# One-hots of two sparse stages made by ScalarE instead of VectorE

## What was changed

In the row sums the one-hots of the first three windows of each turn are made by ScalarE: six Squares of (number - key), 128x128 each, into a new buffer, and then one Relu of (1 - square) over all 768 columns. The other six windows stay with VectorE. In the second gather ScalarE makes all one-hots in the same way, eight Squares and one Relu in place over 1024 columns for each half of a turn, and VectorE keeps only the copy of the indices, which now alone releases the row loads. The first gather is as before.

```diff
@@ -728,7 +728,8 @@
                  "new", "st_done", "mv_done", "sd_done", "rs_done", "normed", "total")
         (cleared, w_in, counted, keyed, ready, summed, added, picked, turned, nT_done, down, new, st_done, mv_done, sd_done,
          rs_done, normed, total) = (sem(n) for n in names)
-        ticks = sem("ticks")
+        ticks, ready0, parted = sem("ticks"), sem("ready0"), sem("parted")
+        apart = sb("apart", [P, 2 * T, P], F32)
         bound = (sh.E + NB * (2 * P - 1)) // (2 * P)
         assert all(-(-bound * (k + 1) // NB) <= R * (k + 1) for k in range(NB)) and turns == NB
         block = cx.enter_context(nc.Block())
@@ -771,7 +772,10 @@
                 for j in range(z, z + T):
                     g.wait_ge(row_in[j], 16 * i + 16)
                 if not (isinstance(i, int) and i == 0):
-                    g.wait_ge(ready, (i - 1) * (R // T) + z // T + 1)
+                    if z:
+                        g.wait_ge(ready, 2 * i - 2 + z // T)
+                    else:
+                        g.wait_ge(ready0, i)
                 tick(g, ticks)
                 base = c.base[1][:, bass.ds(R * i + z, T)].rearrange("p (t o) -> p t o", o=1).to_broadcast([P, T, 2])
                 g.tensor_tensor(krel[:, z:z + T, :], rows[:, z:z + T, :, D], base, ALU.subtract).then_inc(keyed, 1)
@@ -814,8 +818,10 @@
             t.sem_inc(new, 1)
 
             def window(i, j):
-                if j % T == 0:
-                    t.wait_ge(ready, i * (R // T) + j // T + 1)
+                if j == 0:
+                    t.wait_ge(ready0, i + 1)
+                elif j % T == 0:
+                    t.wait_ge(ready, 2 * i + j // T)
                 if j >= B:
                     t.wait_ge(added, R * i + j - B + 1)
                 elif not (isinstance(i, int) and i == 0):
@@ -869,8 +875,29 @@
                 a.activation(flat(c.xn[:, b, :]), flat(c.x[:, b, :]), ACT.Identity, bias=shift[:, 0:1],
                              scale=rs[:, 0:1]).then_inc(normed, 1)
 
+            def mark(i):
+                a.wait_ge(keyed, (R // T) * i + 1)
+                if not (isinstance(i, int) and i == 0):
+                    a.wait_ge(summed, R * i - R + T)
+                    a.wait_ge(ready0, i)
+                for t in range(T):
+                    for o in range(2):
+                        ins = a.activation(apart[:, 2 * t + o, :], c.row[:, :], ACT.Square, bias=krel[:, t, o:o + 1],
+                                           scale=-1.0)
+                ins.then_inc(parted, 1)
+                a.wait_ge(parted, i + 1)
+                a.activation(hot[:, 0:T, :, :].rearrange("p t o k -> p (t o) k"), apart[:, :, :], ACT.Relu,
+                             bias=c.ones[:, 0:1], scale=-1.0).then_inc(ready0, 1)
+
+            mark(0)
+            mark(1)
             lift(1)
-            with a.Fori(2, turns + 1) as i:
+            mark(2)
+            with a.Fori(2, turns - 1) as i:
+                lift(i)
+                norm(i - 1)
+                mark(i + 1)
+            for i in (turns - 1, turns):
                 lift(i)
                 norm(i - 1)
             norm(turns)
@@ -924,10 +951,8 @@
                 v.wait_ge(rs_done, 2 * i - 1)
                 v.scalar_tensor_tensor(shift[:, :], mv[:, 0:1], -1.0, rs[:, :], ALU.mult, ALU.mult).then_inc(rs_done, 1)
 
-            def turn(i, last=False):
+            def turn(i):
                 first = isinstance(i, int) and i == 0
-                if first:
-                    mark(i, 0)
                 if not first:
                     for j in range(R - T, R):
                         add(i - 1, j)
@@ -940,17 +965,14 @@
                 mark(i, 2 * T)
                 for j in range(T, 2 * T):
                     add(i, j)
-                if not last:
-                    mark(i + 1, 0)
                 if not first:
                     measure(i)
 
             turn(0)
             turn(1)
             turn(2)
-            with v.Fori(3, turns - 1) as i:
+            with v.Fori(3, turns) as i:
                 turn(i)
-            turn(turns - 1, last=True)
             for j in range(R - T, R):
                 add(turns - 1, j)
             finish(turns - 1)
@@ -1364,7 +1386,8 @@
         m.psK = cx.enter_context(nc.psum_tensor(f"{name}_psK", [P, 512], F32))
         m.psA = cx.enter_context(nc.psum_tensor(f"{name}_psA", [P, m.B, 512], F32))
         m.row_in = [sem(f"row_in{j}") for j in range(U)]
-        m.ready = sem("ready")
+        m.ready, m.marked, m.parted = sem("ready"), sem("marked"), sem("parted")
+        m.scalar = name == "g2"
         m.summed = sem("summed")
         m.added = sem("added")
         m.counted = sem("counted")
@@ -1389,7 +1412,7 @@
     def window(m, t, i, j):
 
         if j % m.H == 0:
-            t.wait_ge(m.ready, 2 * i + j // m.H + 1)
+            t.wait_ge(m.marked if m.scalar else m.ready, 2 * i + j // m.H + 1)
         t.wait_ge(m.row_in[j], 16 * i + 16)
         if not (isinstance(i, int) and i == 0 and j < m.B):
             t.wait_ge(m.added, U * i + j - m.B + 1)
@@ -1405,6 +1428,29 @@
         key = c.krel[:, w].rearrange("p (h o) -> p h o", o=1).to_broadcast([P, H, P])
         row = m.psK[:, 0:P].rearrange("p (o k) -> p o k", o=1).to_broadcast([P, H, P])
         v.tensor_tensor(m.hot[:, H * h:H * h + H, :], row, key, ALU.is_equal).then_inc(m.ready, 1)
+
+    def number(m, v, i, h):
+
+        H, c = m.H, m.c
+        if not (isinstance(i, int) and i == 0):
+            v.wait_ge(m.summed, U * i - U + H * h + H)
+            tick(v, m.ticks)
+        v.tensor_copy(m.idx[:, H * h:H * h + H], c.idx[:, bass.ds(U * i + H * h, H)]).then_inc(m.ready, 1)
+
+    def mark(m, a, i, h):
+
+        H, c = m.H, m.c
+        if not (isinstance(i, int) and i == 0):
+            a.wait_ge(m.summed, U * i - U + H * h + H)
+        if not (isinstance(i, int) and i == 0 and h == 0):
+            a.wait_ge(m.marked, 2 * i + h)
+        for j in range(H):
+            key = c.krel[:, bass.ds(U * i + H * h + j, 1)]
+            ins = a.activation(m.hot[:, H * h + j, :], c.row[:, :], ACT.Square, bias=key, scale=-1.0)
+        ins.then_inc(m.parted, 1)
+        a.wait_ge(m.parted, 2 * i + h + 1)
+        a.activation(m.hot[:, H * h:H * h + H, :], m.hot[:, H * h:H * h + H, :], ACT.Relu, bias=c.ones[:, 0:1],
+                     scale=-1.0).then_inc(m.marked, 1)
 
     def add(m, v, regs, i, j):
 
@@ -1581,14 +1627,14 @@
 
 
     def turn(i):
-        m.prepare(v, i, 0)
+        m.number(v, i, 0) if m.scalar else m.prepare(v, i, 0)
         if not (isinstance(i, int) and i == 0):
             for j in range(m.H, U):
                 m.add(v, regs, i - 1, j)
         v.load(regs, m.c.blkno[0][0:1, bass.ds(i * U, U)])
         if after and not (isinstance(i, int) and i < 3):
             after(i - 1)
-        m.prepare(v, i, 1)
+        m.number(v, i, 1) if m.scalar else m.prepare(v, i, 1)
         if finish and not (isinstance(i, int) and i < 3):
             finish(i - 1)
         for j in range(m.H):
@@ -1775,6 +1821,8 @@
                     norm(i - 1)
                 if not (isinstance(i, int) and i < 4):
                     note(i - 2)
+                if not (isinstance(i, int) and i == NB + 1):
+                    m.mark(a, i, 1)
                 a.wait_ge(turned, i - 1)
                 if not (isinstance(i, int) and i == 2):
                     a.wait_ge(down, i - 2)
@@ -1784,10 +1832,16 @@
                 if not (isinstance(i, int) and i == 2):
                     lift(i - 1)
 
-            network(2)
-            network(3)
-            with a.Fori(4, NB + 2) as i:
+            for i in range(2):
+                m.mark(a, i, 0)
+                m.mark(a, i, 1)
+            for i in range(2, 4):
+                m.mark(a, i, 0)
                 network(i)
+            with a.Fori(4, m.turns) as i:
+                m.mark(a, i, 0)
+                network(i)
+            network(NB + 1)
             keep(NB + 1)
             root(NB + 1)
             norm(NB + 1)
```

## The computation

```python
def _L0_gnn_ref(x, edge_row, edge_col, edge_weight, weight, bias):
    gathered = edge_weight[:, None] * x[edge_col]
    neigh = jax.ops.segment_sum(gathered, edge_row, num_segments=N_NODES)
    w_self, w_neigh = (weight[:D_IN], weight[D_IN:])
    out = x @ w_self + neigh @ w_neigh + bias
    return out
...
def _gin_agg(h, src, dst, eps, n_nodes):
    agg = jax.ops.segment_sum(h[src], dst, num_segments=n_nodes)
    return (1.0 + eps) * h + agg
h = _gin_agg(x, src, dst, eps1, n)
h = jax.nn.relu(h @ W1a + b1a)
h = jax.nn.relu(h @ W1b + b1b)
h = _gin_agg(h, src, dst, eps2, n)
h = jax.nn.relu(h @ W2a + b2a)
out = h @ W2b + b2b
```

## The kernel as it stood

| what | value |
|---|---|
| median of 3 runs | 2729.3 us (2725.97 to 2732.56) |
| the profiled execution | 2733.75 us, span 2732.0 us |
| TensorE busy | 2291.5 us (84%) |
| VectorE busy | 1289.9 us (47%) |
| ScalarE busy | 826.0 us (30%) |
| GpSimd busy | 1510.5 us (55%) |
| row sums, VectorE's one-hots | first at 654.7 us, last at 905.6 us |
| second gather, TensorE's products | first at 1693.6 us, last at 2237.7 us |

### One profiled run, no edit

How to read it: one execution, slowest core, us unless ns; L and a number is a source line. 1 busy time by engine, 2 the same in 40 slices (tenths; PEclk the granted TensorE clock), 3 DMA queues, 4 the chain that set the end, 5 groups by cost and what they waited for, 6 DMA issues and landing times. The chain is left out here.

```text
span 2732.0 us, 51525 instructions
## 1 busy us (share of the span) xinstructions
PE 2291.5 (84%) x10555; PEld 1569.6 (57%) x10556; DVE 1289.9 (47%) x3586; ACT 826.0 (30%) x2370; POOL 1510.5 (55%) x1581
## 2 busy tenths in 40 slices
PE   4677787875999699698889896888899984999998
PEld 1244444444777488456666664344444444999997
DVE  6444444334676423444444442666677755222222
ACT  4655555551111246311222221011111111333332
POOL 1677777774212111277777773767777742444443
PEclk8676667667999799889999998999999996999999
DMA  2133333334777300333443434777777766211221
GB/s 60 51 100 101 98 102 102 104 104 148 230 232 231 89 9 20 95 114 116 121 117 116 121 117 96 226 237 249 221 214 214 215 145 194 35 31 32 36 34 26
DMA packets 221458, 334.93 MB, mean 123 GB/s; under 512 B 100785, under 2 KB 131077, under 8 KB 221274
## 3 DMA queue, kind: packets, MB, share of 16 engines
q0 software_dynamic: 83968, 228.83, 29.6%
q1 hardware_dynamic: 137174, 105.07, 13.4%
q10 hardware_dynamic: 260, 0.40, 0.1%
HBM read 258.97 MB, written 79.45 MB: 124 GB/s over the span
## 5 line engine op out<-in xcount | busy, mean ns | idle before, releaser
L1384 POOL DMA_INDIRECT g_grows<-table,g_idx x832 | 786.2, 945 | 339.6 <-issue 196.7
L1396 PE MATMUL g_psA<-g_grows,g_hot 128*128 128x256 f32 (+1 forms) x1664 | 674.0, 518 | 138.5 <-DMA g_grows<-table,g_idx 89.2
L1396 PEld LDWEIGHTS g_psA<-g_grows,g_hot 128*128 128x128 f32 x1664 | 288.6, 196 | 407.2 <-issue 177.4
L700 POOL DMA_INDIRECT spread_rows<-pay,placei x416 | 404.6, 972 | 139.8 <-issue 92.9
L1416 DVE TENSOR_TENSOR e<-g_psA,e 128x512 f32 x416 | 287.5, 691 | 161.4 <-PE g_psA L1396 109.8
L588 DVE TENSOR_SCALAR hot<-row,base,rec_w 128x128 bf16<-128x128 f32 x416 | 155.0, 373 | 319.0 <-DMA spread_rows<-pay,placei 300.6
L1416 DVE TENSOR_TENSOR xn<-g_psA,xn 128x256 f32 x416 | 176.2, 424 | 264.5 <-PE g_psA L1396 242.4
L630 PE MATMUL psG<-e,hotT 128*128 x1248 | 269.5, 362 | 16.7 <-ACT pay L675 3.6
L825 PE MATMUL r_psA<-r_rows,r_hot 128*128 128x256 f32 x900 | 216.9, 387 | 45.0 <-DVE r_hot L893 41.9
L2163 POOL DMA_INDIRECT out_dram<-e_y,token_to x56 | 129.2, 2307 | 216.2 <-DVE e_y L2136 214.2
L675 ACT ACTIVATE pay<-psG,rec_w 128x256 f32<-128x256 f32 x416 | 195.8, 474 | 115.5 <-PE psG L630 95.3
(11 more groups left out here) (335 smaller groups left out, 2831.0 us busy)
## 6 DMA issues: line engine op xcount, KB each, us to landing
r_rows<-spread_rows SPq DMA_DIRECT2D x225, 257.0 KB, 3.0
e<-in_L_ffn_W_dram SPq DMA_DIRECT2D x16, 1024.0 KB, 6.4
g_grows<-table,g_idx POOLq DMA_INDIRECT x832, 3.5
rec_w<-records SPq DMA_DIRECT2D x416, 2.0 KB
spread_rows<-pay,placei POOLq DMA_INDIRECT x416
table<-g_out SPq DMA_DIRECT2D x25, 256.0 KB
tokens<-g_pay SPq DMA_DIRECT2D x25, 128.0 KB
x<-in_x_dram SPq DMA_DIRECT2D x1, 3072.0 KB
```

Source lines behind the costliest of these rows:

```text
L700: g.indirect_dma_start(dram.spread, bass.IndirectOffsetOnAxis(ap=place[:, j:j + 1], axis=0), pay[:, j, :], None, bounds_check=sh.E - 1, oo ...
L1384: g.indirect_dma_start(m.rows[:, j, :], None, m.table, bass.IndirectOffsetOnAxis(ap=m.idx[:, j:j + 1], axis=0)).then_inc(m.row_in[j], 16)
L1396: t.matmul(m.psA[:, j % m.B, 0:m.F], m.hot[:, j, :], m.rows[:, j, :], start=True, stop=True).then_inc(m.summed, 1)
```

## Forecast, written ahead of the run

The prediction took TensorE's wait for VectorE's one-hots to cost the row sums and GpSimd's row loads to bound the second gather. Gains of 10 + 9 = 19 us off 2729, a few discounted, gave 2712 us, between 2700 and 2728.

## Measured

The edit hardly moved the run time (-0.36%).

The changed kernel takes 2720.46 us (2716.22 to 2725.70, 11 runs), before 2729.3 us (2725.97 to 2732.76, 11 runs). The ratio is 0.9964, with a 95% interval of 0.9955 to 0.9973: 8.8 us faster, where 17 were forecast.

A forecast was written before the change was run, and what follows sets the result against it.

The forecast's parts named there:

- the sign: Whole kernel: faster than 2729 us, chance 0.79; within 0.2% 0.13, slower 0.08.
- The bound of the gather: Second gather: GpSimd's issue of row loads, 416 x 1.245 = 518 us, of 537 us from first to last.
- this term: Second gather: half of the 19 us above GpSimd's 518 us, mostly waits for VectorE's mark, counted as 9 us gained.
- the other term: Row sums: most of TensorE's 0.71 us wait per turn can go, counted as 10 us gained.
- its two reasons: Second gather: indices freed before the 1.22 us of one-hots, and VectorE relieved of 2.4 us of each 20 us turn.
- The step that failed: Row sums: 0.4 us a turn x 25 turns = 10 us gained by taking the first third's one-hots from VectorE.
- the loop from row load through keys, ScalarE's one-hots and product: Row sums: this loop allows about 9.8 us a turn, against 10.24 us before.
- this fits barely: Row sums: keys come at 804.47, ScalarE needs 2.7 us, and TensorE wants this third near 807.8.

## Review

### Why the sign was right and the size only half

**Main cause of the outcome.** The change made the kernel 8.8 us faster (0.9964 [0.9955, 0.9973]) because in the second gather GpSimd's row loads no longer wait for the one-hots. GpSimd issues 416 loads of 0.945 us with 0.30 us between, 518 us, and was the limit of the stage. Before, one semaphore behind VectorE's 1.22 us of one-hots released indices and one-hots together. Releasing the indices alone, with all one-hots still on VectorE, brought the stretch from 539.9 to 527.7 us; the full change brought it to 527.5. Kernels that kept the old gather and changed only the row sums took 536.8 and 537.4 us in it, so the gain of the stretch is 9 to 14 us, and about 11 on average. The gather's change alone took 12.3 us off the kernel, the early release alone 8.6 us, with intervals that overlap.

**The bound of the gather was read rightly.** The prediction took 518 us as the floor, saw 19 us of waits above it in 537 us from first to last load, and counted 9 as gained. The loads now take 526.1 us from first to last (1687.7 to 2213.8), 11.3 us less, and the first one starts 1.1 us earlier after the copy of the number row: 12.4 us in all, 3 more than counted. That the total of 2720.46 us lies between the forecast 2700 and 2728 is owed to this term and to the width of the range, and not to the other term.

**Of its two reasons the first was enough.** The prediction named both the earlier release and VectorE's relief by 2.4 us of each turn. In that stage VectorE was waiting already, 110 us for TensorE's products before and 142 us after, so the relief became more waiting. With the early release in place, leaving the one-hots on VectorE cost the stage nothing measurable (527.7 us against 526.1 and 527.5).

**The step that failed is the row sums, mis-sized at 10 us.** They measured 268.7 us before and 269.5 us after; other kernels with the old row sums took 269.3 and 269.7 us, one with only the row sums changed 269.0. With this part changed alone the kernel took 2729.70 us against 2732.09 (0.9992 [0.9983, 1.0001]). The prediction saw rightly that TensorE waited once a turn for VectorE, 0.71 us, and that this wait would go. It did. It also named the limit that took its place, the loop from row load through keys, ScalarE's one-hots and product, but gave that loop 9.8 us without a working and took every turn to run at it. The turns measured 10.10 us on average, against 10.22 before. Three readings put this right:

- ScalarE takes 2.83 us for six squares and a Relu (1.86 and 0.94 us, and 0.03 between), against 2.7 estimated and 0.96 on VectorE. From the end of the keys to the end of the one-hots it is 3.0 us. The prediction judged that this fits barely, and left no room for the 0.17 us ahead of the squares and for keys that come late: TensorE waited 22 times 0.97 us within the stage.
- Turns alternate: short ones of 9.58 to 9.90 us, about as forecast, and long ones of 10.06 to 11.08 us, where before nearly all took 10.2. From the first transpose to the last it is 239.5 us instead of 242.3: 2.8 us over 24 turns, 0.12 a turn, where 0.4 was counted.
- The start was left out. In the first turn nothing hides ScalarE: the first product came at 657.95 us, not 655.69, of which 1.8 us are ScalarE's longer time for the one-hots and 0.5 us keys that came later. TensorE then waited 1.41 us for the first one-hots of the second turn, and the first transpose came at 672.70, not 669.04. These 3.7 us eat the 2.8. Counted from the last scatter, the first transpose came after 26.4, 27.0 and 27.1 us in the kernels with the old row sums and after 30.0 us in both with the new, so the start costs 2.9 to 3.6 us.

**That ScalarE's chain is the cause was shown.** With only the row sums changed, and two squares instead of six and a Relu over 256 columns in all turns but the first, the turns fell to 9.6 us, the row sums from 269.0 to 257.0 us and the kernel from 2729.70 to 2717.29 us, 12.4 us less. Its sums are incomplete, but row loads and VectorE's adds had as much to do, so it was not they that kept the turns at 10.1 us. Row sums of 257.0 us are 11.7 less than before: the 10 us of the prediction would have been there had ScalarE needed 1.4 us from the keys to the one-hots and not 3.0.

**ScalarE's price could have been had more closely.** The trace after has 386 ns for one 128x128 square with its bias from memory, 0.935 us for the Relu of 768 columns and 1.148 us for that of 1024. The Trainium skill, "ScalarE: Activation LUTs", in the section "What ACT_TABLE_LOAD costs", gives about 280 ns and 0.833 ns a column for an activation whose bias is a pointer, and about 93 ns of overlap between neighbours. By that, which is an estimate, the six squares and the Relu take 387 + 5 x 294 ns and 920 ns, 2.78 us; the trace agrees within 0.1 us. The prediction's 0.285 us a square came from activations of the same width in the gather and was 8% too low.

**What stays open.** Why turns alternate, rather than settle between, is not shown. The two parts alone measured 12.3 and 2.4 us of gain, the whole 8.8 us in another session; the intervals are too wide to say whether the parts add up. The relief of VectorE without the early release was not tried.

### What to carry to other kernels

When one semaphore releases two consumers, look which of them is the stage's limit: here a short copy (0.17 us) was all it needed, and giving the copy a semaphore of its own was worth what moving the work to another engine was. Work moved off a busy engine onto an idle one sits in the loop with its new duration: add up the loop through the new engine (load, keys, 2.8 us of one-hots, product), with the waits between, before counting the old wait as gained, and add the first turn, in which nothing hides it. And read an unchanged stage in more than one execution before a difference of a few microseconds in it is believed: the old gather took 536.8, 537.4 and 539.9 us.

### What the runs showed of the hardware

The interval at which GpSimd issued indirect loads did not change with the load on VectorE: 945 or 946 ns and 0.30 us between them before (VectorE 1.22 us of one-hots for every eight loads), after (none) and with the early release alone. ScalarE's six squares in a row took 1.86 us although one takes 0.386 us, so they overlap by about 0.09 us each.
